# Both histogram halves of a fused token, attention and expert kernel placed later in TensorE's turns

**Trace summary.** One profiled execution on the slowest core, in us unless ns is written; L12 is line 12 of the kernel. 1 busy time (PEld: TensorE's weight loads), 2 busy tenths in 40 slices (PEclk: granted clock), 3 DMA queues, 4 the chain that ended last, 5 costly groups with the idle time before them and its releaser, 6 DMA issues.

```text
span 736.7 us, 19887 instructions
## 1 busy us (share of the span) xinstructions
PE 646.4 (88%) x5653; PEld 500.3 (68%) x5653; DVE 654.6 (89%) x5536; ACT 512.9 (70%) x958; POOL 338.4 (46%) x470
## 2 busy tenths in 40 slices
PE   4798999878888989899999999999999897988776
PEld 3577677657766767677777777777777675765554
DVE  1547899999999999999999999999999999899961
ACT  4776775878776577778778778678678675456531
POOL 2113543545545335653653653653643635235644
PEclk9998999999999879989889889889889898699987
DMA  7300000000000000000000000000000000000000
GB/s 183 124 1 1 2 2 6 5 1 5 6 3 1 3 1 1 5 7 2 4 6 4 3 6 4 4 5 6 1 5 6 2 5 1 5 6 5 1 6 12
DMA packets 9928, 8.44 MB, mean 11 GB/s; under 512 B 2389, under 2 KB 8762, under 8 KB 9690
## 3 DMA queue, kind: packets, MB, share of 16 engines
q1 hardware_dynamic: 9818, 7.16, 3.5%
HBM read 5.63 MB, written 1.52 MB: 10 GB/s over the span
## 4 chain that ended last, share of the span: by engine, by line
DVE 43%; PE 22%; issue 12%; ACT 12%; POOL 6%; POOLq 0%; ACTq 0%; DVEq 0%
DVE idx L1701 7%; DVE rest L1691 7%; DVE top L1686 5%; DVE ohlo L1804 5%; PE wide L421 4%; POOL qks L2228 4%; DVE idx L1706 4%; PE wide L361 3%; DVE top L1696 3%; PE hist L472 3%; PE mid L370 3%; DVE ctop L1762 3%; DVE crest L1768 2%; DVE wh L1807 2%; ACT L962 2%
## 5 line engine op out<-in xcount | busy, mean ns | idle before, releaser
L2228 POOL TENSOR_TENSOR qks<-exs,poss 128x1024 f32<-128x1024 f32 x24 | 57.9, 2414 | 146.5 <-DVE wh L1807 82.3
L1804 DVE TENSOR_SCALAR ohlo<-kt 128x256 bf16<-128x256 bf16 x768 | 106.5, 241 | 0.0
L1701 DVE FIND_INDEX8 idx<-top,scs 128x8 uint32<-128x64 f32 x384 | 76.0, 226 | 0.0
L1706 DVE FIND_INDEX8 idx<-top,rest 128x8 uint32<-128x64 f32 x384 | 75.8, 230 | 0.0
L1691 DVE MATCH_REPLACE8 rest<-top,scs 128x64 f32<-128x64 f32 x384 | 75.5, 215 | 0.2 <-issue 0.2
L2261 POOL TENSOR_TENSOR cell<-sv 128x64 f32<-128x64 f32 (+1 forms) x144 | 58.7, 443 | 26.6 <-issue 23.0
L472 PE MATMUL hist<-wh,ohlo 128*128 128x48 bf16 x1536 | 52.1, 191 | 11.2 <-ACT hs L1075 6.9
L472 PEld LDWEIGHTS hist<-wh,ohlo 128*128 128x128 bf16 x1536 | 48.5, 101 | 17.5 <-issue 10.3
L1075 ACT ACTIVATE hs<-hist 128x384 f32<-128x384 f32 x96 | 41.2, 481 | 25.1 <-PE hist L472 25.1
L1686 DVE MAX8 top<-scs 128x8 f32<-128x64 f32 x384 | 52.7, 213 | 4.0 <-ACT scs L1025 3.8
L344 PE MATMUL wide<-hnTs,wqk 128*128 128x128 f32 x384 | 51.9, 293 | 2.8 <-ACT hnTs L948 2.7
(11 more groups left out here) (196 smaller groups left out, 1934.3 us busy)
## 6 DMA issues: line engine op xcount, KB each, us to landing
hs<-in_xT_dram SPq DMA_DIRECT2D x1, 1536.0 KB
out_dram<-out_sb SPq DMA_DIRECT2D x93, 16.0 KB, 1.5
h_all<-in_txt_dram SPq DMA_DIRECT2D x4, 240.0 KB, 4.4
wqk<-in_wqkT_dram SPq DMA_DIRECT2D x1, 512.0 KB, 3.6
wtok<-in_tok_wT_dram SPq DMA_DIRECT2D x1, 384.0 KB
h_all<-in_txt_dram SPq DMA_DIRECT2D x4, 64.0 KB, 2.0
wv<-in_wvT_dram SPq DMA_DIRECT2D x1, 256.0 KB, 4.2
fwq<-in_ffn_wq_dram SPq DMA_DIRECT2D x1, 256.0 KB
```

The costliest lines, as they stand in the source:

```text
L1701: last = V.max_index(idx[:, n, 0:8], top[:, n, 0:8], scs[:, n, :])
L1706: last = V.max_index(idx[:, n, 8:16], top[:, n, 8:16], rest[:, n, :])
L1804: V.tensor_scalar(ohlo[:, :, i, :], lo, i - MIDDLE, None, ALU.is_equal)
L2228: G.tensor_tensor(qks[:].rearrange("p c i -> p (c i)"), exs[:], poss[:], ALU.add).then_inc(S["qk"], 1)
```

**Old kernel.**

| | before |
|---|---|
| median of 3 runs | 739.69 us |
| the profiled execution | 738.51 us |
| its span | 736.7 us |
| mean granted TensorE clock | 0.915 |
| VectorE (DVE) busy | 654.6 us (89%) |
| TensorE (PE) busy | 646.4 us (88%) |
| ScalarE (ACT) busy | 512.9 us (70%) |
| GpSimd (POOL) busy | 338.4 us (46%) |
| DVE share of the chain that ended last | 43% |
| PE / ACT / POOL / issue share of it | 22% / 12% / 6% / 12% |

**Task.**

```python
h = concat([patches(x) @ w + b, txt], axis=1)
# linear attention, causal over the steps
n = layernorm(h)
q, k, v = elu(n @ Wq.T) + 1, elu(n @ Wk.T) + 1, n @ Wv.T
state = cumsum(v[..., :, None] * k[..., None, :])        # over steps
h = h + layernorm(n + (0.125 * state @ q) @ Wo.T) * gamma + beta
# experts by product keys
n = layernorm(h)
q = layernorm64(n @ ffn_Wq.T + bq) * g + b
s0, ix0 = top_k(unit(q[..., :32]) @ unit(keys0).T, 16)
s1, ix1 = top_k(unit(q[..., 32:]) @ unit(keys1).T, 16)
fs, pos = top_k(s0[..., :, None] + s1[..., None, :], 16)  # 256 pairs
fi = (ix0[..., :, None] + ix1[..., None, :])[pos]         # expert number
h = h + sum(gelu(n @ down[fi]) * softmax(fs) * up[fi])
```

**Patch.** In the last turn written out and in the ten turns of TensorE's loop, `hist1` goes from behind the scores mask and attention matmuls (`at_ps`) to behind the output projection (`attn_ps`), and `hist2` goes from behind the transpose `hn2T_ps` to behind the variance matmuls (`var_ps`). In ScalarE's loop the copy `hs1` goes from behind the evacuation `at` to behind `yn`, the scale and shift of the second norm. The work itself is the same.

```diff
@@ -712,19 +712,19 @@
             inner_ps(4, "vsq", 9)
             norms_ps(9, "sigma", 9)
             at_ps(11, "pos", 11)
-            hist1(5, "hs1", 4)
             kt2(6)
             ot_ps(11, "v", 11)
             scores_ps(9, "at", 11)
             attn_ps(11, "ngm", 9)
+            hist1(5, "hs1", 4)
             warm(10, fourth[:], "gelu", 4)
             hn2T_ps(10, "yn", 11)
-            hist2(5, "hs1", 5)
             hnT_ps(12, "hn2T", 10)
             kt3(6)
             qc_ps(10, "ot", 11)
             qk_ps(12, "scores", 9)
             var_ps(10, "hnT", 12)
+            hist2(5, "hs1", 5)
             vTa_ps(10, "gelu", 4)
             out_ps(4, "sigma", 10)
             vTb_ps(10)
@@ -734,19 +734,19 @@
             for i in range(13, 23):
                 norms_ps(i - 3, "outc", i - 9)
                 at_ps(i - 1, "pos", i - 1)
-                hist1(i - 7, "hs2", i - 8)
                 kt2(i - 6)
                 ot_ps(i - 1, "v", i - 1)
                 scores_ps(i - 3, "at", i - 1)
                 attn_ps(i - 1, "ngm", i - 3)
+                hist1(i - 7, "hs2", i - 8)
                 warm(10, fourth[:], "gelu", i - 8)
                 hn2T_ps(i - 2, "yn", i - 1)
-                hist2(i - 7, "hs1", i - 7)
                 hnT_ps(i, "hn2T", i - 2)
                 kt3(i - 6)
                 qc_ps(i - 2, "ot", i - 1)
                 qk_ps(i, "scores", i - 3)
                 var_ps(i - 2, "hnT", i)
+                hist2(i - 7, "hs1", i - 7)
                 vTa_ps(i - 2, "gelu", i - 8)
                 out_ps(i - 8, "sigma", i - 2)
                 vTb_ps(i - 2)
@@ -1391,7 +1391,6 @@
             for i in range(12, 23):
                 v(i - 1)
                 at(i - 1)
-                hs1(i - 7)
                 idx_f(i - 4)
                 ot(i - 1)
                 ctexp(i - 5)
@@ -1399,6 +1398,7 @@
                 std2(i - 1)
                 hn2(i - 2)
                 yn(i - 1)
+                hs1(i - 7)
                 hn(i)
                 ktA2(i - 6)
                 hn2T(i - 2)
```

**Outcome.** Run time went up by 1.6%.

The changed kernel takes 751.47 us (median of 6 runs, 747.34 to 753.04) against 739.53 us for the kernel before beside it: a ratio of 1.0155, 95% interval 1.0123 to 1.0187, so 1.6% slower, clear of the noise though small. One run of all that follow, a run of 741.48 us of the changed kernel with two buffers, lay 1.8% above the fastest of its kernel at a lower granted clock, 0.938 against 0.954 or more in the others, and is left out everywhere. The profiled execution has a span of 749.1 us against 736.7 us, 12.4 us more.

What follows compares the result with a forecast made beforehand. VectorE was taken to set the pace; per turn -0.4 to -0.7 (projection) +0.9 (copy) +0.5 (half's end), with up to 0.6 more from transposes, gave some 8 to 17 us over 11 turns: 750 us, range 743 to 757.

Steps and rivals of the forecast that it cites:

- VectorE sets the pace: Middle turns: VectorE works nearly without a pause, waiting each turn only before the second norm's statistics, 0.87 us.
- The closed loop over the one-hot build: Middle turns: next one-hot build waits for the late second half, +0.5 us, and ScalarE's copy adds +0.9 us a turn.
- The earlier projection, -0.4 to -0.7 us a turn: TensorE's attention matmuls start sooner, so the output projection comes earlier and VectorE's statistics wait shrinks by as much.
- Up to 0.6 us more from transposes that are pushed back: Per turn, up to 0.6 us more where warm matmuls and ScalarE's copy push the transposes.
- Nothing changes after the turns: Work behind the 11 turns: the prediction said nothing there changes.
- The way to the other side: Copy hides in ScalarE's idle time, chain keeps 0.68 us, TensorE longer at full clock: 735 us; chance of faster 0.07.

**Why the kernel became slower, and what of the prediction held.**

**The main cause.** The one-hot build of the next tile (its first instruction writes `ohhi`) overwrites `ohlo` and `wh`, which the second histogram half still reads. Put behind the variance matmuls, with ScalarE's copy of the first half on the path ahead of it, that half ends 0.1 us before the build starts, after VectorE, the busiest engine, has waited 1.18 us for it, in each of the 11 turns that the change touches: 12.9 us in all. Longer waits before the norm statistics added 3.0 us, and the rest of the profiled execution was 3.6 us shorter, which leaves the loss of 12.4 us in the span. With the second half alone put back the kernel took 740.3 us, with the copy alone moved off that path 740.6 us, with two buffers for `ohlo` and `wh` 732.0 us, against 751.5 us for the changed kernel and 739.5 us for the kernel before. The late second half is not enough by itself: in the kernel before, moved alone, it gave 738.9 us, with a wait of 0.42 us in most turns that shorter waits before the statistics made good.

**VectorE sets the pace: right.** Its own work in the 11 turns is 291.9 us before and 292.1 us after; all that changed is what it waits for.

**The closed loop over the one-hot build: right.** The prediction said that the second half's 5.06 us of slack before the next one-hot build would be used up, so that VectorE waits, for the half itself and for ScalarE's 0.87 us copy. Measured: with the second half alone late the wait before the build was 0.42 us in most turns, and with the copy moved off the path it was 0.42 us too, so the copy makes up 0.76 of the 1.18 us. The prediction's terms for it, 0.46 us by the half's end and 0.87 us by the copy, add up to 1.33 us, 0.15 us too much.

**The earlier projection, -0.4 to -0.7 us a turn: this step failed.** With the first half gone from ahead of the attention matmuls, the output projection was to come earlier and VectorE's wait of 0.87 us before the norm statistics was to shrink. In the six turns of 27.6 us the wait vanished altogether, but in the other five it was 2.2 to 2.5 us, and over the 11 turns it rose from 8.7 to 11.7 us, a loss of 3.0 us where a gain of 4 to 8 us was forecast. The prediction took the half-clock stretch for a fixed part of a turn. It is none: it lasted 6.8 us in nearly every turn before, and 3.4 or 10.2 us after, and when it reaches into the scores matmuls they take 3.67 us instead of 1.99. The wait went with this length and not with the place of the first half. In all eight kernels that were run, with the first half early or late, it was nought in every turn with one stretch of 3.4 us or none, 0.2 to 1.2 us with one of 6.8 us, and 1.5 to 3.0 us with one of 10.2 us. With 6.8 us of half clock it was 0.7 to 1.1 us in the kernel before and 1.1 us where the first half came late; the stretch lay about 2 us later in the turn there, so the two are not quite alike. And with the second half put back and the first half still late, the kernel took 740.3 us against 740.1 us for the kernel before beside it: no gain.

**Up to 0.6 us more from transposes that are pushed back: not found as such.** The pause of 1.29 us before the transpose is part of the loop already counted. The turns cost 16.0 / 11 = 1.45 us more on average, within the 0.7 to 1.6 us forecast: 1.17 us by the wait before the one-hot build and 0.27 us by the one before the statistics, with no third part.

**Nothing changes after the turns: wrong by 3.8 us.** The last part was faster, in the one execution of each that was profiled. In it a wait of VectorE of 3.19 us for the scores was gone, and over the 132.0 us that follow the turns the mean granted clock was 0.91 before, over the same work after, in 127.2 us, 0.95. That the clock is the cause there was not tested, and the same work ahead of the turns varied by up to 4.7 us between the executions of all the kernels run.

So the forecast of 750 us stands near 751.5 us by a right main mechanism and some luck. The loop cost 12.9 us where the prediction's two terms give 11 x 1.33 = 14.6, the waits before the statistics gave +3.0 us instead of about -6, and the work behind the turns -3.8 us instead of 0; the second error is partly cancelled by the other two.

**The way to the other side** was that the copy hides in ScalarE's idle time and that TensorE stays at full clock more of the turn, for 735 us. Neither came with one buffer. With two, TensorE had no half clock in nine of the 11 turns: 26.3 us a turn and 732.0 us.

The Trainium skill, in "TensorE: Matmul & The Clock Gate", section "Part 1: The HAM clock gate", says that the clock is gated to one of two states, 1.2 or 2.4 GHz. The trace agrees: every stretch read is at 0.50, at 1.00 or across a change between them. The same section says that activity releases the throttle. No run here shows what activity that takes. Busy time does not tell the turns apart: a turn of the kernel before had matmuls for 25.6 of 27 us and a mean clock of 0.87, while with two buffers it was 23.0 of 26 us at 1.00, but the same matmuls take longer at half clock (1.97 against 1.09 us for those of the attention), so the higher busy time is in part what the low clock does.

**What to carry to other kernels.**

Before moving a reader of a single buffer later, look up who overwrites the buffer next and at what time; 5 us of slack looked ample here, but the second histogram half ended 0.42 us a turn too late, and a 0.86 us copy put on the path ahead of it cost 0.76 us more. A move that frees one path of an engine should be weighed together with the buffer that it makes scarce: the new order was 12 us slower than the old one with one buffer, and about 4 us faster where both had two, by three runs. Where TensorE's clock changes within a turn, a gain of a few tenths of a us on its path can't be forecast from one turn of the trace; read several turns.

**What the hardware showed that was not expected.**

The same instructions in the same order had half-clock stretches of 3.4 us in some turns and of 10.2 us in others, in one execution, and turns of 27.6 and 30.1 us with them. Moving only one of ScalarE's copies, with TensorE's order untouched, took the stretches of 10.2 us out of all but the first of the turns. With two buffers, where VectorE hardly waits, TensorE had longer pauses than before (1.25 us before the attention matmuls and 1.27 us before the transpose, against none before the first and 0.42 us before the transposes in the kernel before), and yet kept its full clock over nine of the 11 turns. One pause was gone there: TensorE's wait for GpSimd ahead of the scores mask, nought in all of the 11 turns but the first, was 0.85 to 0.86 us in those ten turns of the changed kernel and 0.45 to 0.84 us in the kernel before. In the turns of all eight kernels every fall of the clock but one came within 3 us of that point. That this pause brings the fall is not shown: with the second half alone late it was 0.86 us too, and five of the turns kept full clock. What brings the clock down in one turn and not in the next stays open.
